# Two of the seven pair products of a step as three rounded matmuls instead of one f32 matmul

**Trace summary.** How to read it: one execution, slowest core, us unless ns; L and a number is a source line. 1 busy time by engine, 2 the same in 40 slices (tenths; PEclk the granted TensorE clock), 3 DMA queues, 4 the chain that set the end, 5 groups by cost and what they waited for, 6 DMA issues and landing times.

```text
span 651.2 us, 13344 instructions
## 1 busy us (share of the span) xinstructions
PE 634.4 (97%) x2679; PEld 488.6 (75%) x2679; DVE 560.1 (86%) x1427; ACT 545.9 (84%) x1908; POOL 373.2 (57%) x332
## 2 busy tenths in 40 slices
PE   5989989999999999999999999999999999999998
PEld 5876667777777777777777777777777777787675
DVE  2876989989889898898899988989889898898993
ACT  1767688998989989899898898988989989899882
POOL 6764685666656666556567565666656666233002
PEclk9999999999999999999999999999999999999999
DMA  6045233031230321302212033031230212200300
GB/s 228 8 104 144 67 96 101 11 94 30 74 99 12 91 52 52 98 11 91 76 29 97 11 91 99 7 96 24 79 99 12 91 39 65 97 5 8 137 2 0
DMA packets 29834, 42.77 MB, mean 66 GB/s; under 512 B 16791, under 2 KB 25628, under 8 KB 27345
## 3 DMA queue, kind: packets, MB, share of 16 engines
q1 hardware_dynamic: 24019, 41.18, 19.9%
q0 software_dynamic: 5664, 1.36, 2.8%
q10 hardware_dynamic: 130, 0.00, 0.0%
HBM read 39.24 MB, written 1.91 MB: 63 GB/s over the span
## 4 chain that ended last, share of the span: by engine, by line
PE 87%; issue 4%; POOL 4%; DVE 2%; ACT 1%; DMA 1%; POOLq 0%; DVEq 0%
PE y_ps L964 20%; PE y_ps L965 20%; PE y_ps L966 20%; PE x_ps L950 13%; PE s_ps L976 5%; POOL acc_g L492 2%; POOL gathered L482 1%; PE y_ps L1103 1%; PE y_ps L1102 1%; PE y_ps L1101 1%; DMA S<-in_table,rows_sb 1%; ACT prod L598 1%; PE x_ps L1049 1%; PE rows_ps L1036 1%; DVE acc_v L788 0%
## 5 line engine op out<-in xcount | busy, mean ns | idle before, releaser
L598 ACT ACTIVATE prod<-y_ps,x_rows 128x128 f32<-128x128 f32 x1216 | 338.5, 391 | 49.1 <-PE y_ps L966 41.1
L964 PE MATMUL y_ps<-w_hi,x_hi 128*128 128x512 f32 (+1 forms) x640 | 308.7, 482 | 1.9 <-DVE acc_v L781 1.0
L492 POOL TENSOR_TENSOR acc_g<-acc_g,prod 128x512 f32<-128x512 f32 x126 | 171.5, 1361 | 171.7 <-ACT prod L598 170.3
L965 PE MATMUL y_ps<-w_lo,x_hi 128*128 128x512 f32 (+1 forms) x640 | 249.5, 390 | 0.0
L966 PE MATMUL y_ps<-w_hi,x_lo 128*128 128x512 f32 (+1 forms) x640 | 249.1, 389 | 0.0
L781 DVE SCALAR_TENSOR_TENSOR acc_v<-y_ps,x_rows,acc_v 128x128 f32<-128x128 f32 x768 | 215.3, 342 | 3.2 <-PE y_ps L966 0.7
L482 POOL DMA_INDIRECT gathered<-in_table,rows_now x168 | 181.3, 1079 | 55.1 <-issue 39.7
L788 DVE TENSOR_TENSOR acc_v<-acc_v,prod 128x512 f32<-128x512 f32 (+1 forms) x192 | 138.6, 722 | 52.4 <-ACT prod L598 51.6
L964 PEld LDWEIGHTS y_ps<-w_hi,x_hi 128*128 128x128 f32 x640 | 120.4, 188 | 45.1 <-DVE acc_v L781 1.7
L965 PEld LDWEIGHTS y_ps<-w_lo,x_hi 128*128 128x128 f32 x640 | 120.7, 189 | 39.8
L966 PEld LDWEIGHTS y_ps<-w_hi,x_lo 128*128 128x128 f32 x640 | 120.2, 188 | 25.6
(11 more groups left out here) (120 smaller groups left out, 330.8 us busy)
## 6 DMA issues: line engine op xcount, KB each, us to landing
x_shifted<-x_scratch SPq DMA_DIRECT2D x20, 1228.5 KB
x_rep<-x_scratch SPq DMA_DIRECT2D x21, 175.5 KB
x_diag<-x_rows SPq DMA_DIRECT2D x176, 7.5 KB
gathered<-in_table,rows_now POOLq DMA_INDIRECT x168
S<-in_w SPq DMA_DIRECT2D x6, 416.0 KB, 6.6
w_raw<-in_w SPq DMA_DIRECT2D x1, 1344.0 KB, 7.6
x_scratch<-gathered SPq DMA_DIRECT2D x21, 58.5 KB
w_raw<-in_w SPq DMA_DIRECT2D x1, 960.0 KB, 4.7
```

Source lines behind the costliest of these rows:

```text
L492: nc.gpsimd.tensor_tensor(acc_g[:, tp, 0:width], acc_g[:, tp, 0:width], prod[:, SLOT[c], 0:width], ALU.add).then_inc(g_op, 1)
L598: last = nc.scalar.activation(into[:, i * CROSS:(i + 1) * CROSS], y_bank(c)[:, i * CROSS:(i + 1) * CROSS], ACT.Copy, scale=x0_rows[:, par, ...
L964: mm(y, hi, w1_hi[:, w], start=True, stop=False)
L965: mm(y, hi, w1_lo[:, w], start=False, stop=False)
```

**Timings so far.**

| what | value |
|---|---|
| median of 3 | 650.48 us (648.2 to 652.53) |
| profiled execution | 653.0 us, span 651.2 us |
| TensorE matmul busy | 634.4 us (97%) |
| VectorE busy | 560.1 us (86%) |
| ScalarE busy | 545.9 us (84%) |
| GpSimd busy | 373.2 us (57%) |
| TensorE clock granted | 0.997 |
| chain that ended last | PE 87%; of it pair chunks (L950) 13% |
| VectorE, product of a pair chunk (L707) | x147, mean 603 ns |
| VectorE, idle ahead of L788, for ScalarE's products | 51.6 us |

**Task.**

```python
for W in filters:                       # three layers, 128 outputs each
    z = einsum('bfd,bgd->bfgd', x0, xk).reshape(b, f * g, d)
    cur = einsum('bpd,pm->bmd', z, W)
    outs.append(cur)
    xk = cur
z = sum(concatenate(outs, axis=1), axis=-1)
h = concatenate([z, dense_ctx], axis=1)
h = maximum(h @ W_top1 + b_top1, 0)
h = maximum(h @ W_top2 + b_top2, 0)
y = h @ W_top3
```

**Patch.** Pair chunks 2 and 5 of each step, from the fourth step's pairs on (s > 2), are split as the layer-2 operands are. ScalarE rounds the product into `pairs_hi` (behind layer-2 chunks 8 and 18), VectorE subtracts it into `pairs_lo` (behind chunks 10 and 20, the first chunks of tiles 1 and 2), and TensorE does three f32r matmuls with `w0_hi` and `w0_lo`, which are made once. The sum of pair chunk 5 moves from behind chunk 22 to behind chunk 23. For room, `wt2_sb` lies over `x0_diag` and is loaded after the last use of that, and `wt1_context_raw` lies over `y_row`.

```diff
-AT_SUM = [7, 10, 13, 16, 19, 22, 25]
+AT_SUM = [7, 10, 13, 16, 19, 23, 25]
...
+SPLIT = [2, 5]
+AT_HIGH = [8, 18]
+AT_REST = [10, 20]
...
+            def round_pairs(s, k):
+                c, width = SPLIT[k], tiles_of(s) * P
+                act.wait_ge(pairs_ready, (s - 1) * PAIR_CHUNKS + c + 1)
+
+                before = SPLIT[k - 1] + 1 if k else SPLIT[-1] + 1 - PAIR_CHUNKS
+                act.wait_ge(pairs_used, (s - 1) * PAIR_CHUNKS + before)
+                nc.scalar.activation(pairs_hi[:, 0:width], pairs[:, c % PAIR_BUFS, 0:width],
+                                     ACT.Copy).then_inc(pairs_hi_ready, 1)
...
                             if at == rows_at(s):
                                 copy_rows(s + 1, 1 - par, pair + par)
+                            if at in AT_HIGH and is_split(s + 1):
+                                round_pairs(s + 1, AT_HIGH.index(at))
...
+            nc.scalar.activation(
+                w0_hi[:, :, :], w0[:, :].rearrange("p (c h) -> p c h", h=CROSS)[:, 2:6:3, :],
+                ACT.Copy).then_inc(w0_hi_ready, 1)
             run_steps(act, step)
...
+            act.wait_ge(wt2_loaded, 16)
             nc.scalar.activation(wt2_hi, wt2_sb[:, :, :], ACT.Copy).then_inc(wt_hi_ready, 1)
...
+            def rest_of_pairs(s, k):
+                c, width = SPLIT[k], tiles_of(s) * P
+                dve.wait_ge(pairs_hi_ready, splits_to(s, k))
+                nc.vector.tensor_tensor(pairs_lo[:, 0:width], pairs[:, c % PAIR_BUFS, 0:width],
+                                        pairs_hi[:, 0:width],
+                                        ALU.subtract).then_inc(pairs_lo_ready, 1)
...
+                        if is_first(s) and at == AT_R0:
+                            rest_of_w0()
                         if has(s, 1):
+                            if at in AT_REST and is_split(s + 1):
+                                rest_of_pairs(s + 1, AT_REST.index(at))
                             if at in multiplies_at(s):
                                 multiply_pairs(s + 1, 1 - par, multiplies_at(s).index(at))
...
-                pe.wait_ge(pairs_ready, i + 1)
-                mm(out, w0[0:rows, w], pairs[0:rows, buf, 0:width], start=first,
-                   stop=final).then_inc(pairs_used, 1)
+                if c in SPLIT and is_split(s):
+                    k = SPLIT.index(c)
+                    pe.wait_ge(pairs_lo_ready, splits_to(s, k))
+                    hi, lo = pairs_hi[0:rows, 0:width], pairs_lo[0:rows, 0:width]
+                    mm(out, w0_hi[0:rows, k, :], hi, start=first, stop=False)
+                    mm(out, w0_lo[0:rows, k, :], hi, start=False, stop=False)
+                    mm(out, w0_hi[0:rows, k, :], lo, start=False, stop=final).then_inc(pairs_used, 1)
+                else:
+                    pe.wait_ge(pairs_ready, i + 1)
+                    if isinstance(s, int) and s == 2:
+                        pe.wait_ge(w0_lo_ready, 1)
+                    mm(out, w0[0:rows, w], pairs[0:rows, buf, 0:width], start=first,
+                       stop=final).then_inc(pairs_used, 1)
```

More of the change, by code:

```diff
@@ L59 @@
 W2_FIELDS = 3
-MLP_LOADS = 12
+MLP_LOADS = 11
 W2_WHOLE = 3
@@ L167, in program @@
         pairs = sb("pairs", [GF, PAIR_BUFS, GROUPS * P], f32)
+        w0_hi = sb("w0_hi", [GF, len(SPLIT), CROSS], f32r)
+        w0_lo = sb("w0_lo", [GF, len(SPLIT), CROSS], f32r)
+        pairs_hi = sb("pairs_hi", [GF, GROUPS * P], f32r)
+        pairs_lo = sb("pairs_lo", [GF, GROUPS * P], f32r)
         w1_hi = sb("w1_hi", [P, FIELDS * CROSS], f32r)
@@ L180, in program @@
         wt1_sb = sb("wt1_sb", [P, 3, HIDDEN1], f32)
-        wt1_context_raw = sb("wt1_context_raw", [3 * CONTEXT, HIDDEN1], f32)
         wt1_context_parts = sb("wt1_context_parts", [3 * CONTEXT, HIDDEN1], f32r)
-        wt2_sb = sb("wt2_sb", [P, HIDDEN1 // P, HIDDEN2], f32)
         wt3_sb = sb("wt3_sb", [P, HIDDEN2 // P], f32)
@@ L193, in program @@
         x0_diag = sb("x0_diag", [P, 2, GROUPS, SPT * FCOLS], f32)
+        wt2_sb = x0_diag[:, :, :, :].rearrange("p i t w -> p (i t w)")[
+            :, 0:HIDDEN1 // P * HIDDEN2].rearrange("p (k m) -> p k m", m=HIDDEN2)
         x1_hi = sb("x1_hi", [P, 2, GROUPS * P], f32r)
@@ L201, in program @@
         y_row = sb("y_row", [P, BATCH], f32)
+        wt1_context_raw = y_row[0:3 * CONTEXT, :]
         with ExitStack() as until_rounded:
@@ L256, in program @@
         mlp_loaded = sem("mlp_loaded")
+        wt2_loaded = sem("wt2_loaded")
         w2_loaded = [sem(f"w2_loaded{i}") for i in range(len(W2_LOADS) - 1)]
@@ L275, in program @@
         w0_ready = sem("w0_ready")
+        w0_hi_ready, w0_lo_ready = sem("w0_hi_ready"), sem("w0_lo_ready")
+        pairs_hi_ready, pairs_lo_ready = sem("pairs_hi_ready"), sem("pairs_lo_ready")
         w1_hi_ready = sem("w1_hi_ready")
@@ L325, in pair_rows, with splits_to, is_split @@
             return GF
+        def splits_to(s, k):
+            return (s - 3) * len(SPLIT) + k + 1
+        def is_split(s):
+            return not isinstance(s, int) or s > 2
         def wait(engine, semaphore, value):
@@ L386, in load_later @@
             def load_later():
-                for dst, src in ((wt1_sb[:, :, :], wt1), (wt2_sb[:, :, :], wt2),
-                                 (wt3_sb[:, :], wt3), (bt1_sb[:, :], bt1), (bt2_sb[:, :], bt2),
+                for dst, src in ((wt1_sb[:, :, :], wt1), (wt3_sb[:, :], wt3), (bt1_sb[:, :], bt1), (bt2_sb[:, :], bt2),
                                  (w2_whole[:, :], w2[:, 0:W2_WHOLE * CROSS])):
@@ L458, in _ @@
                 sp.dma_start(w2_raw[:, cols], w2[:, cols]).then_inc(w2_loaded[i], 16)
+            sp.wait_ge(s_made, TILES)
+            sp.dma_start(wt2_sb, wt2).then_inc(wt2_loaded, 16)
             sp.wait_ge(y_ready, 1)
@@ L708, in multiply_pairs, with rest_of_w0 @@
                                         shifted, ALU.mult).then_inc(pairs_ready, 1)
+            def rest_of_pairs(s, k):
[4 more added lines that the diff above has]
+                                        ALU.subtract).then_inc(pairs_lo_ready, 1)
+            def rest_of_w0():
+                dve.wait_ge(w0_hi_ready, 1)
+                nc.vector.tensor_tensor(
+                    w0_lo[:, :, :], w0[:, :].rearrange("p (c h) -> p c h", h=CROSS)[:, 2:6:3, :],
+                    w0_hi[:, :, :], ALU.subtract).then_inc(w0_lo_ready, 1)
             def expand_tile(t):
```

**Estimate beforehand.** TensorE, busy 97% of the span, was taken as the bound. Two waits less the saving, 18 x (0.65 + 0.35 - 0.22), made 14 us more, plus under 1 us for loads and rounding: 664 us, between 652 and 673.

**Outcome.** The changed kernel takes 667.38 us (median of four, 666.89 to 669.11) where the kernel before took 649.55 us on the same chip. By these medians it is slower by 17.8 us. The profiled execution took 667.12 us, its span is 665.3 us, 14.1 us above the span before (that execution took 653.0 us and was a long one). So the loss is 14 to 18 us, by the measure taken.

The account below looks back on a forecast made before the run.

Parts of the forecast that it names:

- The saving: TensorE's split pair chunks: three rounded passes, 0.54 us, replace two f32 passes, 0.65 us; 0.11 us a chunk, 4.0 us in all.
- The first wait: TensorE at chunk 13 waits for the subtraction behind tile 0's merge: about 0.7 us every step, counted as 0.65.
- The claim under it: VectorE's queue up to the first subtraction holds work and no idle time that could shrink, so the wait comes every step.
- The second wait: TensorE waits for the subtraction behind tile 1's merge: 0.3 to 0.6 us a step, counted as 0.35.
- The steps: 18 full steps, each longer by 0.65 + 0.35 - 0.22 us, 14 us more in all.
- The added work overloads ScalarE and VectorE: Rival in the experiments: extra instructions push both nearly full engines over, whatever TensorE waits for; unused halves then give 660 us or more.
- The moved sum, the later loads and the rounding of w0 cost the time: Side costs of the change; the prediction put the later small-weight loads and the one rounding of w0 under 1 us.
- The way out that the prediction named: VectorE's slow products part from GpSimd's work, merges come 0.7 us earlier against TensorE, both waits vanish: 646.5 us.
- the theory: Time is lost because TensorE waits for the two subtractions, which stand behind the merges in VectorE's queue.

**Why the prediction was right.**

**The main cause.** TensorE, which sets the time, waits twice in every step of three tiles for a subtraction of VectorE, the rest (`pairs_lo`) of a split pair product, that stands in VectorE's queue behind the merge of a tile's two sums. The weight load of the first split chunk stands idle 0.73 to 0.77 us and that of the second 0.39 to 0.50 us, and a step takes 27.34 us instead of 26.69. The proof is by place: with the sums put one layer-2 chunk later and the second subtraction put ahead of the merge, with all the added work kept, a step takes 26.48 us and the kernel 650.7 us, where the kernel before took 652.0 us on that chip (ratio 0.9979, 0.9948 to 1.0011): the loss is gone.

**The saving was sized right.** The prediction set 0.65 us for the two f32 passes against three times 0.18 us, 0.11 us a chunk. With the same waits but f32 passes, a step was 0.23 us longer than in the changed kernel, twice 0.11. With the first split alone and no wait, it was 0.11 us shorter than before. The Trainium skill (FP8 and Floating Point Precision, "TensorE Precision Notes") has true FP32 as four passes through the array; by that alone, an estimate, four passes of 384 columns stand against three. The trace agrees in the direction only: 0.65 us against 0.54 us is less than four to three. The three passes started 0.18 us apart, and the weight load of each took 0.19 us; whether the loads hold them was not tried.

**The first wait was read from the rows of before.** Before the change, VectorE's next slot behind the merge was at 313.79 us and the weight load of that chunk at 313.69 us. The subtraction, 0.55 us long, would so end at 314.35. From this the prediction had a wait of about 0.7 us, of which it counted 0.65. The load stands 0.75 us in the changed kernel. With this split alone a step takes 27.18 us, and with its sum one chunk later 26.58 us, so the wait costs TensorE 0.60 us a step. The claim under it, that VectorE's queue has no idle time there that could shrink, held: the wait came in every step.

**The second wait was a little smaller.** It was put at 0.3 to 0.6 us and counted as 0.35. The second split adds 0.17 us a step, so its wait costs 0.17 + 0.11 = 0.28 us. The two waits make 0.88 us, which is also what a step was longer with the same waits and f32 passes. The merge that was picked from the trace was a late one, as the prediction had allowed: it came 9.20 us after that of tile 0, where 8.95 to 9.04 us is usual.

**What the sum left out.** The steps were to cost 18 times 0.78 us, 14 us; measured are 0.65 us a step, some 12 us. The rest was not foreseen: the loss is 14.1 us between the two profiles, some 16 us by the ratio and 17.8 us between the medians. Another 2.9 us come in one step: a product of VectorE takes 2.37 us there while GpSimd works, in the kernel before as well, at no cost; now TensorE waits 1.75 us for what follows it, and then runs for about 3 us with passes 0.43 us apart instead of 0.23, in a stretch whose mean granted clock is 0.66. With the same stand of 1.75 us and no fall of the clock, in the run with f32 passes behind the waits, that step lost 1.6 us; so some 1.3 us, an estimate from the two, go to the clock. The two errors, steps set 2.3 us too dear and no odd step, work against each other, and that 664 us came so near is in part luck. What lies beyond the steps, 2 to 3 us between the medians, was not placed.

**The rivals.** "The added work overloads ScalarE and VectorE" falls as the main cause: with the halves made and not used, a step takes 26.70 us, as before, and the kernel 653.8 us against 650.5. Those 3.3 us (0.3% to 0.7%) are real by their interval. The regular steps do not show them; the profile has 1.7 us in the one step where GpSimd holds up VectorE's product, and the rest was not found. "The moved sum, the later loads and the rounding of w0 cost the time" falls too, since the kernel that took 650.7 us has them all. The way out that the prediction named, VectorE parting from GpSimd once TensorE waits, did not come; it went the other way. With both sums one chunk later and nothing else moved, one addition of VectorE took 1.99 us beside GpSimd's, the second weight load stood 0.73 to 0.91 us, and the kernel still took 661.4 us. That run had been expected at 645 to 649 us, so the theory needed the move of the second subtraction to be shown.

**What to carry to other kernels.**

Work moved onto engines with spare time is free only if its result is there when the bottleneck asks; for each new edge, compare the end that the producer would have in its next free slot with the consumer's start, in the trace of the kernel as it is. Here that comparison, a slot at 313.79 us and 0.55 us of work against a weight load at 313.69 us, gave the sign and most of the size. A place in a shared list of chunks is not a time: VectorE reached "behind chunk 10" as late as TensorE reached "behind chunk 13", and one place more for the consumer, and one less for the producer (ahead of the merge), turned a loss of 0.65 us a step into a gain of 0.21. Over the whole kernel that gain is not clear of the noise.

**What the runs showed of the hardware.**

- VectorE instructions with both inputs in SBUF were held up by GpSimd's additions. Three of them ended 0.42 or 0.43 us after GpSimd's addition did (217.94 after 217.52, 245.66 after 245.23, and 346.32 after 345.90, the last a product of 2.37 us that is otherwise 0.55). The Trainium skill (SBUF — State Buffer, "Who interferes with whom") says that a VectorE instruction with two SBUF inputs and a GpSimd instruction that reads SBUF contend, and that the order of issue decides which of them is blocked. The first place agrees: VectorE's addition started 0.70 us into GpSimd's. In the second it started 0.27 us ahead of GpSimd's addition (243.67 against 243.94) and was still held for all of it; a gather of GpSimd was under way when it started, until 243.91.
- That gather matters, by the traces. In the run with both sums one chunk later, all seventeen such VectorE instructions that started 0.24 to 0.61 us before the end of a gather, with an addition of GpSimd right behind the gather, took 1.99 to 2.37 us (counted between 100 and 600 us); those that started 0.9 us or more before the end of one took the usual 0.68 us. Without a gather at their start, 34 products of the changed kernel that GpSimd's addition caught under way took 0.55 to 0.56 us, and merges beside a gather alone took the usual 0.69 us. What in the chip does this is not shown.
- A wait of TensorE costs less than its weight load's idle time: 0.75 us idle of the load went with 0.60 us more in the step, and 0.39 to 0.50 us with 0.28 us.
- After a stand of 1.75 us TensorE's passes stood 0.43 us apart for about 3 us, which is 1.2 GHz by the granted clock (0.50 at 350 to 352 us); after the regular stands, at most 0.33 us idle by PE's rows, the clock stayed at 1.00. The stand alone does not bring it: with the first split alone the fall came as well, but in the run with f32 passes behind the waits the same stand, up to 355.23 us, was followed by a clock of 1.00.
